# Attention with a gated low-rank expert branch: keys and queries projected first, scores in unsplit fp32, the mask written by ScalarE

### Which function is being tuned?

```python
xn = layernorm(x)                                  # x: (8, 256, 512)
q, k, v = xn @ wq.T, xn @ wk.T, xn @ wv.T          # 32 query heads, 8 key heads of 128
q = q * cos + rotate_half(q) * sin                 # the same for k; k and v repeated 4 times
scores = q @ k.T / sqrt(128) * scale + causal      # scale: per key, for rows from 107 on
attn = softmax(scores) @ v
s = attn @ wo.T
logits = xn @ router_w.T                           # 4 experts, the best 2 kept
delta = sum over e of gate_e * (xn @ A_e.T) @ B_e.T * 4
out = x + s * silu(delta)
```

### Which lines change?

Key head 0 and query pairs 0 and 1 are loaded and projected ahead of the values; pair 1 goes into the score banks of odd steps. The constants (identity, mask) are made by GpSimd instead of loaded. The values of the second half get a buffer of their own, which they share with the normalised tokens and the result.

```diff
-            for what, u in (("v", 0), ("k", 0), ("q", 0)):
-                load(what, u)
-            sp.dma_start(causal_sb[:, :], causal).then_inc(causal_in, 16)
-            sp.dma_start(tab[:, :], tables).then_inc(tables_in, 16)
-            for what, u in (("q", 1), ("k", 1)):
-                load(what, u)
+            load("k", 0)
+            load("q", 0)
+            load("q", 1)
             sp.dma_start(ar[:, :, :], a_r.rearrange("p (c r) -> p c r", c=DC)).then_inc(experts_in, 16)
+            sp.dma_start(tab[:, 0:T_COSQ], tables[:, 0:T_COSQ]).then_inc(k_table_in, 16)
+            sp.dma_start(tab[:, T_COSQ:], tables[:, T_COSQ:]).then_inc(tables_in, 16)
+            load("k", 1)
+            load("v", 0)
...
-            project_v(0, range(TILES), FIRST)
-            project_k(0)
+            keep_clock(2)
+            project_first_k()
             project_q(0, 0)
             project_q(0, 1)
-            project_v(0, range(TILES), LAST)
-            side_work(0)
             project_q(1, 0)
             project_q(1, 1)
+            experts_mid()
             scores(0)
-            experts_mid()
+            side_work(0)
+            project_first_v()
+            project_v(0, range(TILES), LAST)
             project_q(LEAD, 0)
             project_q(LEAD, 1)
```

```diff
-                pe.wait_ge(q_parts, t + 1)
-                pe.wait_ge(k_parts_done, g + 1)
+                pe.wait_ge(q_ready, t + 1)
+                pe.wait_ge(k_ready, g + 1)
...
+                if t >= 2:
+                    pe.wait_ge(seeded, t - 1)
                 for h in range(2):
                     bank = s_ps[t % 2][:, h, :]
-                    nc.tensor.matmul(bank[:, P:ROWS], ident_b[:, :], mask[:, :, :].rearrange("p m k -> p (m k)"),
-                                     start=True, stop=False, skip_group_check=True)
-                    for a, b in ((0, 0), (0, 1), (1, 0)):
-                        nc.tensor.matmul(bank[:, LATE], q_late[a][:, r, h, :], k_parts[b][:, kr, :], start=False,
-                                         stop=False, skip_group_check=True)
+                    if t < 2:
+                        nc.tensor.matmul(bank[:, P:ROWS], ident_b[:, :], mask[:, :, :].rearrange("p m k -> p (m k)"),
+                                         start=True, stop=False, skip_group_check=True)
+                    nc.tensor.matmul(bank[:, LATE], q_full[:, r, h, P:SEQ], k_full[:, kr, :], start=False, stop=False,
+                                     skip_group_check=True)
...
                 project_q(t + LEAD, 0)
+                project_q(t + LEAD, 1)
                 prob_value(t - 1)
-                project_q(t + LEAD, 1)
...
+            def seed_scores(t):
+                if t == 2:
+                    act.wait_ge(seed_done, 3)
+                act.wait_ge(pT_ready, t - 1)
+                nc.scalar.activation(s_ps[t % 2][:, :, 0:ROWS], seed[:, :].unsqueeze(1).to_broadcast([P, 2, ROWS]), ACT.Copy)\
+                    .then_inc(seeded, 1)
...
                 probs_high(t - 1)
-                for what, u in parts[:-1]:
-                    high_part(what, u)
-                q_high(t + 1)
-                if t - 1 in SIDE and SIDE[t - 1][0] == "k":
-                    k_high(SIDE[t - 1][1])
                 exponents(t, 0)
+                exponents(t, 1)
                 attn_high(t - 1)
-                exponents(t, 1)
+                seed_scores(t + 1)
...
+                row_maxima(t)
                 probs_low(t - 1)
                 if t == 2:
                     values_low(1, 1)
-                row_maxima(t)
-                q_low(t + 1)
-                if t - 1 in SIDE and SIDE[t - 1][0] == "k":
-                    k_low(SIDE[t - 1][1])
```

```diff
-            output(b)
+            output(b, [0])
+            output_last_halves()
...
+            def gate_half(half):
+                cols, part = BY_HALF[half], s_ps[(PAIRS - 2) % 2][:, half, 0:DM // 2]
+                dve.wait_ge(y_sum, half + 2)
+                tt(part, part, silu[:, 1, cols], ALU.mult).then_inc(y_gated, 1)
+                dve.wait_ge(most_done, 1)
+                dve.wait_ge(y_gated, half + 1)
+                tt(y[:, 1, cols], part, y[:, 1, cols], ALU.add).then_inc(y_final, 1)
```

More of the change, by code:

```diff
@@ L104, in build @@
         x_sb = sb("x_sb", [P, TILES, DM])
-        xn = sb("xn", [P, TILES, DM])
+        spare = sb("spare", [P, 2 * TILES, DM])
+        xn, y = spare[:, 0:TILES, :], spare[:, TILES:, :]
         xT_hi = sb("xT_hi", [P, DC, SEQ], F32R)
@@ L136, in build @@
         raw_k = sb("raw_k", [P, RING, DM])
-        raw_v = sb("raw_v", [P, DC * VW])
+        raw_v = [sb("raw_v", [P, DC * VW]), spare[:, :, :].rearrange("p t d -> p (t d)")]
         wq = [sb("wq_hi", [P, RING, 2, DC, P], F32R), sb("wq_lo", [P, RING, 2, DC, P], F32R)]
@@ L174, in build @@
         k_in = [sem(f"k_in{r}") for r in range(RING)]
-        v_in = [sem(f"v_in{h}") for h in range(2)]
+        v_in = [sem(f"v_in{i}") for i in range(2 * HALVES)]
         out_done = sem("out_done")
@@ L214, in step_parts @@
                 parts.append(("q", t + LEAD + 1))
+            parts.append(("o", t))
             if t % 2 == 1 and (t + 3) // 2 < KV_HEADS:
                 parts.append(("k", (t + 3) // 2))
-            parts.append(("o", t))
             return parts
@@ L256, in _ @@
+            load("q", 0)
+            load("q", 1)
+            sp.dma_start(ar[:, :, :], a_r.rearrange("p (c r) -> p c r", c=DC)).then_inc(experts_in, 16)
+            sp.dma_start(tab[:, 0:T_COSQ], tables[:, 0:T_COSQ]).then_inc(k_table_in, 16)
+            sp.dma_start(tab[:, T_COSQ:], tables[:, T_COSQ:]).then_inc(tables_in, 16)
+            load("k", 1)
+            load("v", 0)
+            load("q", 2)
+            load("q", 3)
+            load("v", 1)
+            load("o", 0)
             for half in range(2):
-                sp.dma_start(bt[ER * half:ER * (half + 1), :], b_t).then_inc(experts_in, 16)
@@ L258, in _ @@
-            for what, u in (("q", 2), ("v", 1)):
-                load(what, u)
-            for t in range(PAIRS):
+                sp.dma_start(bt[ER * half:ER * (half + 1), :], b_t).then_inc(b_in, 16)
+            for t in range(1, PAIRS):
                 for what, u in step_parts(t):
                     load(what, u)
-            for i, (t, cols) in enumerate(CLOSED):
-                sp.wait_ge(y_final, i + 1)
-                sp.dma_start(out[P * t:P * (t + 1), cols], y[:, t, cols]).then_inc(out_done, 16)
@@ L266, in _ @@
-            sp.wait_ge(out_done, 16 * len(CLOSED))
+            sp.wait_ge(y_final, 1)
+            sp.dma_start(out[P:SEQ, BY_HALF[0]], y[:, 1, BY_HALF[0]]).then_inc(out_done, 16)
+            sp.wait_ge(first_final, 1)
+            sp.dma_start(out[0:P, :], y[:, 0, :]).then_inc(out_done, 16)
+            sp.wait_ge(y_final, 2)
+            sp.dma_start(out[P:SEQ, BY_HALF[1]], y[:, 1, BY_HALF[1]]).then_inc(out_done, 16)
+            sp.wait_ge(out_done, 16 * 3)
         @block.gpsimd
@@ L299, in low_values, with split_b @@
                 pool.wait_ge(wv_hi_done, 2 * half + h + 1)
+                pool.wait_ge(wv_lo_done, 2 * half + h)
                 if half >= 1:
                     pool.wait_ge(v_proj, TILES)
-                low(wv[1][:, chunks].rearrange("p c o -> p (c o)"), raw_v[:, UNIT * h:UNIT * (h + 1)],
+                low(wv[1][:, chunks].rearrange("p c o -> p (c o)"), raw_v[half][:, UNIT * h:UNIT * (h + 1)],
                     wv[0][:, chunks].rearrange("p c o -> p (c o)"), wv_lo_done)
+            def split_b():
+                pool.wait_ge(bthi_done, 1)
+                low(bt_lo[:, :], bt[:, :], bt_hi[:, :], bt_done)
             nc.gpsimd.memset(minus_half[:, :], -0.5).then_inc(half_done, 1)
+            nc.gpsimd.memset(ones[:, :], 1.0).then_inc(ones_done, 1)
+            pool.wait_ge(ones_done, 1)
+            for dst, done in ((ident, ident_done), (ident_b, identb_done)):
+                nc.gpsimd.affine_select(dst[:, :], ones[:, :], [[1, P]], ALU.is_equal, 0.0, base=0,
+                                        channel_multiplier=-1).then_inc(done, 1)
+            pool.wait_ge(zeros_done, 1)
+            for m in range(2):
+                nc.gpsimd.affine_select(mask[:, m, :], zeros[:, :], [[-1, P]], ALU.is_ge, MASKED, base=0,
+                                        channel_multiplier=1).then_inc(mask_done, 1)
+            nc.gpsimd.affine_select(lower[:, :, :, :].rearrange("p t e f -> p (t e f)"), ones[:, 0:TILES * EXPERTS * EXPERTS],
+                                    [[0, TILES], [1, EXPERTS], [-1, EXPERTS]], ALU.is_gt, 0.0, base=0,
+                                    channel_multiplier=0).then_inc(lower_done, 1)
+            pool.wait_ge(lower_done, 1)
             pool.wait_ge(half_done, 1)
@@ L310, in _ @@
                 nc.gpsimd.tensor_tensor(rstd[:, t:t + 1], meanvar[:, t, 1:2], minus_half[:, :], ALU.pow).then_inc(rstd_done, 1)
+            low_part("k", 0)
```

(120 more changed lines are left out.)

191 lines of the change are left out of this document (63 added, 128 removed).

### What did one profiled run look like?

The page is one execution under the profiler, slowest core; times in us unless marked ns, Lnnn a source line. Parts: engine busy times, 40 slices in busy tenths (PEclk is TensorE's granted clock), DMA queues, the critical chain, the costliest instruction groups (busy, mean ns, idle before and its releaser), DMA issues.

```text
span 202.1 us, 3259 instructions; the slowest of 8 cores (198.3 to 202.1 us)
## 1 busy us (share of the span) xinstructions
PE 180.0 (89%) x1156; PEld 158.7 (79%) x1156; DVE 162.7 (80%) x314; ACT 99.5 (49%) x237; POOL 96.9 (48%) x50
## 2 busy tenths in 40 slices
PE   7429996799998999999899979989999899998992
PEld 7317996799897878987789868978898789876771
DVE  1469599996959987999799988999799879686835
ACT  2070063755653656276527653656456543655810
POOL 0266627793534744474446544564446540304400
PEclk9975999699999999999999999999999999999998
DMA  5996997155152315322532242322030303000002
GB/s 145 262 355 188 229 328 280 47 176 192 45 189 85 101 58 174 115 90 84 180 102 86 105 147 116 107 104 107 0 104 0 107 0 105 0 0 3 0 0 104
DMA packets 7808, 23.35 MB, mean 116 GB/s; under 512 B 880, under 2 KB 1520, under 8 KB 7792
## 3 DMA queue, kind: packets, MB, share of 16 engines
q1 hardware_dynamic: 7792, 23.15, 35.2%
HBM read 22.62 MB, written 0.52 MB: 115 GB/s over the span
## 4 chain that ended last, share of the span: by engine, by line
DVE 58%; PE 21%; ACT 10%; DMA 5%; issue 4%; SPq 1%; DVEq 0%; ACTq 0%
DVE rot_q L745 10%; ACT s_ps L617 8%; DVE probs L806 7%; PE q_ps L336 6%; DVE pT_lo L812 5%; PE y_ps L377 5%; DVE q_ps L738 5%; DVE q_full L753 5%; DMA raw_v<-w_v 5%; PE y_ps L498 4%; DVE minus_max L792 4%; DVE attn_lo L816 4%; DVE s_ps L790 3%; DVE rot_k L760 3%; DVE minus_max L794 3%
## 5 line engine op out<-in xcount | busy, mean ns | idle before, releaser
L271 POOL TENSOR_TENSOR wo_lo<-raw_o,wo_hi 128x1024 fp32r<-128x1024 f32 x16 | 38.3, 2391 | 51.2 <-ACT wo_hi L565 51.2
L271 POOL TENSOR_TENSOR wq_lo<-raw_q,wq_hi 128x1024 fp32r<-128x1024 f32 x16 | 38.7, 2420 | 29.4 <-ACT wq_hi L565 27.6
L336 PE MATMUL q_ps<-xT_hi,wq_hi 128*128 128x256 f32 x128 | 33.2, 293 | 7.8 <-DVE q_full L753 7.2
L617 ACT ACTIVATE s_ps<-s_ps,minus_max 128x128 f32<-128x128 f32 x64 | 25.3, 397 | 26.2 <-DVE minus_max L794 26.2
L336 PEld LDWEIGHTS q_ps<-xT_hi,wq_hi 128*128 128x128 f32 x128 | 24.9, 195 | 9.3 <-ACT wq_hi L565 5.4
L336 PE MATMUL q_ps<-xT_lo,wq_hi 128*128 128x256 f32 x128 | 32.0, 284 | 0.0
L625 ACT ACTIVATE pT_hi<-s_ps 128x768 fp32r<-128x768 f32 x16 | 13.0, 812 | 36.0 <-PE s_ps L454 35.8
L498 PE MATMUL y_ps<-wo_hi,attn_hi 128*128 128x512 f32 x64 | 25.7, 401 | 0.3 <-DVE attn_lo L816 0.3
L336 PEld LDWEIGHTS q_ps<-xT_lo,wq_hi 128*128 128x128 f32 x128 | 24.9, 194 | 0.7
L498 PE MATMUL y_ps<-wo_hi,attn_lo 128*128 128x512 f32 x64 | 25.4, 396 | 0.0
L498 PE MATMUL y_ps<-wo_lo,attn_hi 128*128 128x512 f32 x64 | 25.3, 396 | 0.0
(11 more groups left out here) (125 smaller groups left out, 422.3 us busy)
## 6 DMA issues: line engine op xcount, KB each, us to landing
raw_q<-w_q SPq DMA_DIRECT2D x16, 512.0 KB, 3.3
raw_o<-w_o SPq DMA_DIRECT2D x16, 512.0 KB, 3.3
raw_v<-w_v SPq DMA_DIRECT2D x4, 512.0 KB, 8.1
raw_k<-w_k SPq DMA_DIRECT2D x8, 256.0 KB, 3.6
tab<-tables SPq DMA_DIRECT2D x1, 576.0 KB, 9.7
x_sb<-x SPq DMA_DIRECT2D x2, 256.0 KB, 3.5
bt<-b_t SPq DMA_DIRECT2D x2, 128.0 KB, 9.5
out<-y SPq DMA_DIRECT2D x1, 256.0 KB, 2.0
```

The lines of the kernel that those rows point to most:

```text
L271: nc.gpsimd.tensor_tensor(dst, src, hi.bitcast(F32), ALU.subtract).then_inc(done, 1)
L336: yield i, lambda: nc.tensor.matmul(dst, parts[w][:, c, :], xs[:, c, :], start=(i == 0), stop=(i == len(passes) - 1))
L617: a = nc.scalar.activation(s, s, ACT.Exp, bias=minus_max[:, rows, h:h + 1], accum_out=row_sum[:, rows, h:h + 1])
```

### How long did it take before?

| | us |
|---|---|
| time, median of 3 runs | 204.24 (204.0 to 204.32) |
| the profiled execution's time | 203.9 |
| its span on the profiled core | 202.1 |
| TensorE matmul busy | 180.0 |
| VectorE busy | 162.7 |
| ScalarE busy | 99.5 |
| GpSimd busy | 96.9 |

### Did it help?

The edit saved 10.0% of the run time.

The changed kernel takes 183.82 us (median of 4 runs, 183.80 to 183.87) against 204.28 us of the kernel before beside it: a ratio of 0.8996 (95% interval 0.8977 to 0.9015), 20.5 us less.

A forecast was written before the change was run, and what follows sets the result against it. Bound by when real matmuls begin before the steps, then by whichever of nearly full TensorE and VectorE finishes its ring of waits last; 204.2 - 8.7 - 4.8 - 0.7 = 190.0 us, range 185.5 to 196.0.

The forecast's parts named there:

- The steps: In the steps, VectorE losing low parts of q and k cuts TensorE's waits: 3 us plus 1 to 2, summed as 4.8.
- ScalarE's change: In the steps, ScalarE swaps two casts for one mask write, off the path; no time given.
- The start: Before the steps, key weights asked for first let matmuls begin near 10 us; first step near 32 or 33, 8.7 us less.
- The scores on TensorE: Per head, one fp32 matmul of about 0.44 us replaces three split matmuls (0.36 us) and the mask (0.11 us); almost no gain.
- The tail: Last half gated in parts, with one 0.41 us multiply and an add fewer behind TensorE: 0.7 us less.
- The rival: In 16 steps, the fp32 matmul or mask write adds some 0.9 us each, ending near 208 us; slower 0.04.

The follow-up runs named there:

- the whole step put back: The changed kernel with split q and k parts, the old step order and the bf16 mask matmul in every step put back: 192.01 us, ratio 0.9419.

### Why was the prediction wrong?

The direction was right and the size was not: 14.2 us were expected and 20.5 us came. The main cause of the outcome is twofold. From 10.4 us to its end TensorE now works at the upper clock with one wait of 0.3 us, which brings the first step forward by 10.7 us. And the new order of the work inside the steps lets VectorE keep up with TensorE, which takes each step from 10.31 to 9.46 us. With the order of the steps put back alone the kernel took 193.05 us instead of 183.82.

**The steps: 4.8 us expected, 11.1 us measured, and the wrong cause.** This is the step that failed. The prediction took 3 us of the 4.2 us that TensorE waited for rotated queries, and 1 to 2 us of other waits, and gave as the reason that VectorE no longer makes the low parts of q and k. It set no length of a step against TensorE's work in it. Two starts ten steps apart give 10.31 us before, and a step of the changed kernel, which is TensorE's work almost back to back, takes 9.46 us: 8.5 us in ten steps. The waits of TensorE's matmuls in the steps before come to 7.2 us in all their rows, less than the gain. The waits of its weight loads between 42 and 165 us come to 10.2 us; the largest:

```profile
PEld q_ps L336 <- ACT wq_hi L565: 5.4, 5, 1.5
PEld pv_ps L482 <- DVE pT_lo L812: 1.9, 5, 0.7
```

Why the two lists differ was not tried; a short pause may lie under the end that the profile gives the matmul before it. The Trainium skill, "Perfetto Trace Analysis", section "Summary: the profiler window per engine type", says that the end of a TensorE instruction is an estimate. That fits this trace, where projection matmuls of 284 ns each start 0.115 us apart.

The cause was refuted outright. With q and k split again and the new order kept, the kernel took 182.38 us and its step 9.53 us. With the old order and unsplit q and k the step was 10.17 us, and VectorE's wait for the exponentials rose from 9.9 to 28.2 us. Adding the split parts and the mask matmul to that old order made the step only 0.08 us longer. So it was not VectorE's work that set the step but where its wait for the exponentials fell. In the kernel before, the low part of the probabilities stood ahead of the row maxima in VectorE's ring, and the low parts of q and k behind them filled only a part of the wait: 15.5 us of it were left. The change moves the low part of the probabilities into the wait. With that move alone taken back the step was 9.75 us, so it is worth 0.29 of the 0.71 us a step that the whole order is worth. The prediction also put ScalarE's change off the path. There the new order takes a cast of 0.49 us out from between the exponentials of the two heads; that this is the other part is read from the traces and not shown by a run of its own. The reorder was in the diff, and the prediction gave it no term.

**The start: 8.7 us expected, 10.7 us measured; the mechanism was right, the term too small.** Matmuls were to begin near 10 us, and the first projection began at 10.44. From there to the first step at 30.57 us TensorE works back to back for 20.1 us, about the 20 us of matmuls that the prediction counted. Its 32 or 33 us left 2 to 3 us more for idle time or a low clock, and neither came. Before, TensorE had nothing to do from 9.0 to 12.1 us, from 12.9 to 14.6 us and again from 33.8 to 36.7 us, and worked at half its clock behind these pauses:

```profile
16.00:18.00 2.00, 2.00 (x6) 1.56 (x5) 2.00 (x1) 0.00 (x0) 2.00 (x1) 0.50 0.88 242
...
38.00:40.00 2.00, 2.00 (x11) 2.00 (x11) 1.96 (x3) 1.20 (x2) 2.00 (x2) 0.51 0.00 0
```

These windows of the kernel before (us, busy us of PE, PEld, DVE, ACT, POOL, then the granted clock, the DMA's busy share and GB/s) show a busy TensorE at a granted clock of 0.50 and 0.51, its lower level, 1.2 GHz. Of the 10.7 us, 4.2 us are the earlier first projection and 3.0 us the pause for rotated queries; that most of the other 3.5 us is the low clock is an estimate from what is left. A pause put back shows what it is worth: with query pair 1 waiting for the rotation of pair 0, TensorE paused 3.45 us and the kernel took 5.2 us more; with the value weights asked for first, the first projection came 2.3 us later and the kernel took 4.2 us more. Two other parts of the start were not tried: the change puts the value projections behind the first scores, and two more matmuls on zeros ahead of the first projection, where TensorE waited before.

**The scores on TensorE: as predicted.** 0.44 us were expected for the fp32 matmul of 256 columns, and 0.43 us measured. TensorE gains almost nothing there.

**The tail: 0.7 us less expected, 1.8 us more measured.** From TensorE's end to the last VectorE instruction's end it is 1.15 us (176.52 to 177.67) instead of 1.45 us (198.34 to 199.79), as meant but smaller. What the prediction had no term for is an instruction transfer of 8 KB, which fell into the output of the changed kernel and took 1.01 us. In two variants with the same tail and without that packet (q and k split again, and the whole step put back), the stretch from the last transposition to the end is 12.4 us against 12.87 us before, and 14.3 us in the changed kernel with it. That the packet is the cause is read from the traces; no run moves it alone.

**The rival did not come.** An fp32 matmul or a mask write that lengthened each step by 0.9 us was to end near 208 us. The prediction's own terms add up to 209: 204.2 less 8.7 and 0.7, and 16 times 0.9 more. The matmul took the 0.43 us that were expected, and TensorE waits for no mask write in the steps.

### What carries over to other kernels?

Measure the length of a step as the distance between two starts of the same instruction, and set it against the matmuls that the step holds: the difference is the most that removing waits can give (0.85 us a step here), and a list of waits can show less of it. In a ring of two engines look first for the stretch in which one waits with work in its queue that it could already do: here moving one 0.95 us instruction behind the row maxima was worth 0.29 us a step and 3.7 us in all, while taking away some 0.67 us of work a step was worth 0.07 us a step. When a pause of TensorE goes away, count the low clock behind it as well: in the runs here pauses of 3 to 4 us were followed by a loss of 0 to 3 us to it.

### What did the runs show of the hardware that was not expected?

The kernel that does more work, with q and k split, is 1.4 us faster than the changed one. At the end its trace lacks one instruction packet of 8 KB, which in the changed kernel falls into the output: on the slowest cores it is 2.4 us instead of 4.4 us from the last issue to the end. How long the tail of a kernel is can hang on where such a packet falls; in these traces the two go together, and no run moves the packet alone.

The granted clock did not fall behind every pause of the same length. With query pair 1 waiting for the rotation of pair 0, six cores showed the lower level behind pauses of 3.1 to 4.0 us, and two cores did not behind 3.10 and 3.16 us. From the end of the pause to the first transposition of the probabilities it was 15.8 us on these two and 17.1 to 18.3 us on the others.
